# Queries and keys of an attention layer placed by 0/1 matrices instead of through DRAM

## What was changed

- Pieces are placed by matmuls with 0/1 matrices (`picks`, a new input) over 32 rows each, into PSUM, and copied from there by ScalarE into `qs` and `ks` (`stack`, `copy_stack`). The DRAM scratch and its loads are gone.
- A head has 64 rows: 48 of pieces, one for the shift (row 48; in the keys a one, added as the bias of the copy), and the others zero. Products run over all 128 rows.
- Stage one is reordered: chunk 0 is projected in one go, the binarized weights come later, and tables are loaded by chunk. The biases of the linear layers go in by two matmuls with ones, and the residual is added by VectorE straight from PSUM (`add_binarized`) in place of GpSimd.
- The maxima of items 0 and 1 and the shift row of item 0 are computed in stage one. Stage two begins with the scores.

```diff
-PAIR = 2 * STACK
-SHIFT = PAIR
-ROWS = PAIR + 2
+HALF = P // 2
+SHIFT = STACK
...
+PICK_Q, PICK_K = 0, 2
+PICKS = 6
+ONES_COLUMN = 6
+STACK_BANKS = [[(2, 4), (6, 0), (6, 0)], [(2, 4), (2, 4), (2, 4)]]
...
-def load_keys(sp, scratch, kept, c):
-
-    sp.wait_ge(kept["qk_out"][c][0], QK_STORED)
...
+def load_shift(nc, kept, n, rows, signal):
+
+    g, c = ITEMS[n]
     for half in range(2):
+        nc.sync.dma_start(f32(kept["qs"][HALF * half + SHIFT:HALF * half + SHIFT + 1, 2 * g:2 * g + 2, c * CW:c * CW + CW]),
+                          f32(rows[2 * half:2 * half + 2, :])).then_inc(signal, 16)
...
-def load_queries(sp, scratch, kept, c, half, pairs, arrived):
-
-    sp.wait_ge(kept["qk_out"][c][1 + half], QK_STORED)
-    sp.dma_start(f32(kept["qs"][STACK * half:STACK * half + STACK, pairs, c * CW:c * CW + CW]),
-                 scratch["q"][c, half].rearrange("p (d j) s -> (p d) j s", d=D)[:, pairs, :]).then_inc(arrived, 16)
...
+            def copy_stack(c, r):
+
+                cols = slice(c * CW, c * CW + CW)
+                for i in range(2):
+                    act.wait_ge(stack_ready, 2 * (NR * c + r) + i + 1)
+                    bank = STACK_BANKS[c][r][i]
+                    if r:
+                        first = P // 32 * (r - 1) + 2 * i
+                        nc.scalar.activation(qs[:, first:first + 2, cols], ps[:, bank:bank + 2, :], ACT.Copy)\
+                          .then_inc(stack_copied, 1)
+                        continue
+                    for half in range(2):
+                        rows = slice(HALF * half, HALF * half + HALF)
+                        nc.scalar.activation(ks[rows, half, 2 * i:2 * i + 2, cols], ps[rows, bank:bank + 2, :], ACT.Identity,
+                                             bias=bcol[rows, ONES_COLUMN:ONES_COLUMN + 1]).then_inc(stack_copied, 1)
...
             weights_hi()
             x_hi(0)
             more_weights()
+            act.wait_ge(bias_in, 16)
+            values(0)
+            picks_rounded()
+            hi_part(0, 0)
+            magnitudes()
+            hi_part(0, 1)
+            x_hi(1)
+            copy_stack(0, 0)
+            hi_part(0, 2)
+            copy_stack(0, 1)
+            values(1)
+            copy_stack(0, 2)
+            hi_part(1, 0)
+            values_by_key()
             binarized_hi()
-            act.wait_ge(const, CONSTS)
-            act.wait_ge(fixed, 7)
-            values(0)
-            hi_part(0, 0)
-            x_hi(1)
-            for r in range(1, NR):
-                hi_part(0, r)
-
-            act.wait_ge(w_lo, 2)
-            for h in range(2):
-                act.wait_ge(bin_ready, h + 1)
-                nc.scalar.activation(bin_rows[:, h, :], ps[:, BANK_P + h, :], ACT.Copy).then_inc(bin_copied, 1)
-            values_by_key(0)
-            values(1)
-            for r in range(NR):
-                hi_part(1, r)
-            values_by_key(1)
+            hi_part(1, 1)
+            copy_stack(1, 0)
+            hi_part(1, 2)
+            copy_stack(1, 1)
+            copy_stack(1, 2)
+            act.wait_ge(mt_ready, 1)
+            nc.scalar.activation(mt[:, :], ps[0:G, BANK_ROWS, :], ACT.Copy, scale=-1.0).then_inc(mt_done, 1)
...
+            def stack(c, r):
+
+                pe.wait_ge(ql_done, c * NR + r + 1)
+                if (c, r) == (0, 0):
+                    pe.wait_ge(pick_done, 1)
+                    pe.wait_ge(v_done, 1)
+                    pe.wait_ge(rope_done, 3 * 2)
+                elif (c, r) == (0, 1):
+                    pe.wait_ge(rope_done, 3 * NR)
+                    pe.wait_ge(xl_done, 2 * KE)
+                elif (c, r) == (0, 2):
+                    pe.wait_ge(stack_copied, stacks_copied(0, 1))
+                elif (c, r) == (1, 0):
+                    pe.wait_ge(vo_done, 1)
+                    pe.wait_ge(rope_done, 3 * NR + 3 * 2)
+                elif (c, r) == (1, 1):
+                    pe.wait_ge(stack_copied, stacks_copied(1, 0))
+                else:
+                    pe.wait_ge(stack_copied, stacks_copied(1, 1))
+                for piece, part in enumerate((qh, ql)):
+                    for i in (0, 1, 2, 3) if r else (0, 2, 1, 3):
+                        bank = STACK_BANKS[c][r][i // 2] + i % 2
+                        at = 32 * (i if r else i // 2)
+                        which = (PICK_Q if r else PICK_K + 2 * (i % 2)) + piece
+                        mm_ = nc.tensor.matmul(ps[:, bank, :], pick[at:at + 32, which, :], part[at:at + 32, c, r, :],
+                                               start=piece == 0, stop=piece == 1)
+                        if piece == 1 and i % 2:
+                            mm_.then_inc(stack_ready, 1)
...
+            def max_unit(i):
+
+                if i == 0:
+                    pe.wait_ge(zeroed_high, 1)
+                    pe.wait_ge(zeroed_low, 1)
+                    pe.wait_ge(rope_done, 3 * NR + 3 * NR)
+                elif i < ALONE:
+                    pe.wait_ge(max_done, i)
+                elif i == ALONE:
+                    pe.wait_ge(stack_copied, stacks_copied(1, 2))
+                else:
+                    pe.wait_ge(max_done, i - 1)
+                n, u, scores = early_unit(i)
+                unit_products(nc, kept, scores, n, u).then_inc(max_ready, 1)
...
-            pe.wait_ge(fixed, 5)
+            pe.wait_ge(fixed, 6)
             turn(0)
-            project(0, range(2))
+            project(0, range(6))
+            turn(1)
+            stack(0, 0)
+            stack(0, 1)
+            project(1, range(2))
+            stack(0, 2)
+            project(1, range(2, 4))
+            turn_values()
             turn_weights()
-            project(0, range(2, 4))
-            turn(1)
-            project(0, range(4, 6))
-            pe.wait_ge(w_hi, 3 + KE)
-            pe.wait_ge(w_lo, 2 + KE)
-            for t in range(TC):
-                binarized(0, t)
-            turn_values(0)
-            project(1, range(6))
+            project(1, range(4, 6))
+            stack(1, 0)
+            binarized(0, 0)
+            binarized(0, 1)
+            max_unit(0)
+            stack(1, 1)
+            max_unit(1)
+            binarized(0, 2)
+            max_unit(2)
+            binarized(0, 3)
+            max_unit(3)
+            stack(1, 2)
+            max_unit(4)
             binarized(1, 0)
+            max_unit(5)
             binarized(1, 1)
-            turn_values(1)
-
-            pe.wait_ge(qk_in[0], QK_LOADS)
-            pe.wait_ge(rope_done, NC * 3 * NR)
-            for i, u, scores in first_maxima():
-                if i >= 2:
-                    pe.wait_ge(max_done, i - 1)
-                unit_products(nc, kept, scores, 0, u).then_inc(max_ready, 1)
-
-                if i in BINARIZED_BEHIND:
-                    binarized(1, BINARIZED_BEHIND[i])
+            max_unit(6)
+            max_unit(7)
+            max_unit(8)
+            max_rows()
+            binarized(1, 2)
+            max_unit(9)
+            max_unit(10)
+            binarized(1, 3)
+            for i in range(11, len(EARLY_UNITS)):
+                max_unit(i)
...
-            def add_binarized(h):
-                dve.wait_ge(bin_ready, 2 + h + 1)
-                t = TC + 2 * h
-                nc.vector.tensor_tensor(x1[:, t:t + 2, :], ps[:, BANK_P + h, :].rearrange("p (t e) -> p t e", e=E),
-                                        x1[:, t:t + 2, :], ALU.add)
...
+            def add_binarized(c, h):
+                dve.wait_ge(bin_ready, 2 * c + h + 1)
+                nc.vector.tensor_tensor(x1[:, TC * c + 2 * h:TC * c + 2 * h + 2, :],
+                                        ps[:, BANK_BIN + h, :].rearrange("p (t e) -> p t e", e=E),
+                                        xb[:, c, 2 * h:2 * h + 2, :], ALU.add).then_inc(bin_added, 1)
...
     qs, ks, identb, future = (kept[m] for m in ("qs", "ks", "identb", "future"))
     g, (qt, pair, k0, width) = ITEMS[n][0], u
     diagonal = k0 + width == (qt + 1) * P
-    one_bank = diagonal and 2 * width <= CW
     for half in range(2):
-        mm_ = nc.tensor.matmul(scores[:, half, :], qs[0:PAIR, 2 * g + pair, qt * P:qt * P + P],
-                               ks[0:PAIR, half, g, k0:k0 + width],
-                               start=not (one_bank and half), stop=not diagonal)
-        if diagonal and not one_bank:
+        mm_ = nc.tensor.matmul(scores[:, half, :], qs[:, 2 * g + pair, qt * P:qt * P + P],
+                               ks[:, half, g, k0:k0 + width], start=True, stop=not diagonal)
+    if diagonal:
+        for half in range(2):
             mm_ = nc.tensor.matmul(scores[:, half, width - P:width], identb[:, :], future[:, :],
                                    start=False, stop=True)
-    if one_bank:
-        mm_ = nc.tensor.matmul(scores[:, :, width - P:width], identb[:, :],
-                               future[:, None, :].to_broadcast([P, 2, P]), start=False, stop=True)
     return mm_
...
-START_BLOCKS = 4
+START_BLOCKS = 0
```

(180 more changed lines are left out.)

187 lines of the change are left out of this document (79 added, 108 removed).

## What the kernel has to compute

```python
x = L0_attn_x                                   # 4 x 1024 x 256
xn = _layernorm(x)
x = x + attention(xn) + binarized_linear(xn)    # 16 heads of 16 columns, 4 KV heads, rotary, causal
xn = _layernorm(x)
x = x + gated_cumulative_mean(xn) + quantized_gelu_ffn(xn)   # 256 -> 2 x 1024; 256 -> 2048
...
q = _apply_rope(q, cos, sin)
k = _apply_rope(k, cos, sin)
...
scores = jnp.einsum('bhqd,bhkd->bhqk', q, k)
scores = jnp.where(causal[None, None, :, :], -jnp.inf, scores)
attn = jax.nn.softmax(scores / sqrt(D), axis=-1)
out = jnp.einsum('bhqk,bhkd->bhqd', attn, v)
```

## Baseline

| | before |
|---|---|
| time, median of 3 runs | 365.87 us (365.63 to 386.43) |
| span of the profiled execution, slowest core | 363.5 us (358.7 to 363.5 over the cores) |
| TensorE busy | 316.7 us, 87% |
| VectorE busy | 256.0 us, 70% |
| ScalarE busy | 177.8 us, 49% |
| GpSimd busy | 154.3 us, 42% |
| DMA | 24.03 MB in 14618 packets |
| HBM written | 4.52 MB |

### Profiler output for the unedited kernel

How to read it: one execution, slowest core, us unless ns; L and a number is a source line. 1 busy time by engine, 2 the same in 40 slices (tenths; PEclk the granted TensorE clock), 3 DMA queues, 4 the chain that set the end, 5 groups by cost and what they waited for, 6 DMA issues and landing times. The chain is left out here.

```text
span 363.5 us, 4743 instructions; the slowest of 8 cores (358.7 to 363.5 us)
## 1 busy us (share of the span) xinstructions
PE 316.7 (87%) x1758; PEld 221.3 (61%) x1758; DVE 256.0 (70%) x326; ACT 177.8 (49%) x331; POOL 154.3 (42%) x130
## 2 busy tenths in 40 slices
PE   0777888999999999799998857998799977999995
PEld 0457766655545645445444525886678766888884
DVE  6967856669896776953535989699969999931113
ACT  1415110434577775656967732654389913364221
POOL 7135610011432503603312763659544746675430
PEclk9998965569999999969999985999999998999999
DMA  7926798900000101002220201224131110002001
GB/s 196 203 71 171 188 258 212 240 33 1 4 0 22 38 2 59 0 2 60 57 62 0 60 0 52 65 58 104 50 81 57 53 65 2 0 0 60 0 2 58
DMA packets 14618, 24.03 MB, mean 66 GB/s; under 512 B 2770, under 2 KB 5842, under 8 KB 14594
## 3 DMA queue, kind: packets, MB, share of 16 engines
q1 hardware_dynamic: 14596, 23.74, 24.6%
HBM read 19.21 MB, written 4.52 MB: 65 GB/s over the span
## 5 line engine op out<-in xcount | busy, mean ns | idle before, releaser
L586 DVE TENSOR_REDUCE kept_mx<-t_ps 128x2 f32<-128x1024 f32 x64 | 62.9, 1019 | 23.0 <-PE t_ps L568 20.8
L979 ACT ACTIVATE t_pr<-t_ps 128x512 f32<-128x512 f32 (+3 forms) x128 | 49.5, 438 | 45.2 <-PE t_ps L1066 44.0
L1066 PE MATMUL t_ps<-kept_qs,kept_ks 98*128 98x512 f32 (+3 forms) x192 | 63.1, 397 | 2.9 <-ACT t_pr L979 2.1
L568 PE MATMUL t_ps<-kept_ks,kept_qs 96*128 96x512 f32 (+3 forms) x176 | 60.6, 426 | 4.7 <-DVE kept_mx L586 4.4
L943 POOL TENSOR_SCALAR_AFFINE_SELECT t_pr<-t_pr 128x512 f32<-128x512 f32 x32 | 21.5, 672 | 100.3 <-ACT t_pr L979 100.3
L1066 PEld LDWEIGHTS t_ps<-kept_qs,kept_ks 98*128 98x128 f32 x192 | 36.0, 203 | 23.8 <-ACT t_pr L979 15.5
L568 PEld LDWEIGHTS t_ps<-kept_ks,kept_qs 96*128 96x128 f32 x176 | 35.0, 222 | 25.0 <-DVE kept_mx L586 18.2
L1264 POOL TENSOR_TENSOR b_fl<-b_gg,b_fh 128x512 fp32r<-128x512 f32 x23 | 34.9, 1516 | 29.9 <-ACT b_fh L1317 29.7
L976 ACT ACTIVATE t_pr<-t_ps,kept_prefix 128x512 f32<-128x512 f32 x64 | 39.3, 689 | 14.9 <-PE t_ps L1066 14.4
L1044 PE MATMUL t_ps<-t_pr,kept_vv 128*32 128x512 f32 (+3 forms) x384 | 42.6, 517 | 1.8 <-POOL t_pr L943 1.5
L1496 DVE TENSOR_TENSOR b_gg<-b_ps,b_gg 128x512 f32<-128x512 f32 x24 | 16.3, 678 | 35.0 <-ACT b_gg L1310 35.0
(11 more groups left out here) (223 smaller groups left out, 717.1 us busy)
## 6 DMA issues: line engine op xcount, KB each, us to landing
kept_qs<-q_scratch SPq DMA_DIRECT2D x4, 576.0 KB, 7.7
q_scratch<-a_qh SPq DMA_DIRECT2D x4, 512.0 KB, 5.5
early_stage<-in_w_swiglu SPq DMA_DIRECT2D x4, 512.0 KB, 3.9
early_stage<-in_gu_codes SPq DMA_DIRECT2D x8, 256.0 KB, 2.5
early_stage<-in_gu_scales SPq DMA_DIRECT2D x64, 32.0 KB, 2.1
kept_ks<-k_scratch SPq DMA_DIRECT2D x4, 384.0 KB, 5.9
a_xb<-in_x SPq DMA_DIRECT2D x2, 512.0 KB, 7.6
q_scratch<-a_ql SPq DMA_DIRECT2D x4, 256.0 KB, 5.7
```

Of the source, the lines that this page charges most:

```text
L568: mm_ = nc.tensor.matmul(scores[:, half, :], qs[0:PAIR, 2 * g + pair, qt * P:qt * P + P], ks[0:PAIR, half, g, k0:k0 + width], start=not (o ...
L586: return nc.vector.tensor_reduce(dst, scores, AX_X, ALU.max)
L979: nc.scalar.activation(pr[:, k % P_SLOTS, i, off:CW], ps[:, score_bank(G * k + i), off:CW], ACT.Exp, scale=float(D) ** -0.5).then_inc(exp_ ...
L1066: nc.tensor.matmul(ps[:, score_bank(u), off:CW], ks[0:ROWS, i % 2, g, kt * P:kt * P + P], qs[0:ROWS, 2 * g + i // 2, c * CW + off:c * CW + ...
```

## Measured

Change in run time: -0.49%.

The changed kernel took 364.8 us (median), the one before 366.5 us beside it: a ratio of 0.9951, 95% interval 0.9935 to 0.9968. It is faster by half a per cent, near the 364 us forecast.

A forecast was written before the change was run, and what follows sets the result against it. The prediction took a chain through several engines to bound the kernel where the change acts, with TensorE at half clock from about 50 to 77 us. Sum: 365.9 + 2 - 3.5, about 364 us, range 353 to 374.

The forecast's parts named there:

- clock term: TensorE up to about 77 us: the 9 us at half clock shrink by up to 4 us; 3.5 us counted.
- The end of stage one: Stage one ends near 67 us; attention starts near 68.5 us with both items' maxima done.
- The 48 placing matmuls: Added on TensorE inside the chain rotate, split, place, evict: about 0.23 us each in steady flow, 11 us.
- the maxima behind them: VectorE after the last query stack at 53 us: ten maxima and two additions need 12 us more, with hand-offs until near 67.
- The evictions: 16 copies of 1024 columns on ScalarE, inside the chain, each as long as two of 512 columns (1.08 us): 17 us.
- The round trip's price: First maxima wait 1.71 us for queries returning from DRAM; the change removes the round trip and a 3.52 us wait before the first rotation.
- the prediction's 1 us: Attention starts 1 us late, near 68.5 us; with five score blocks not yet issued, 2 us behind.
- the later attention and the last stage stay: After the start of attention and its clock gain, later attention and the last stage keep their times.
- a denser stage: Denser stage one may let TensorE's clock be full from about 68.5 us, shrinking the half-clock time by up to 4 us.

## Afterwards

### Why the prediction was right in its number, and where its steps were not

**The main cause.** The change moved the time by only 0.5% (366.5 to 364.8 us) because two effects of its parts nearly cancel. Products over 128 rows in place of 96 and 98 went with a full TensorE clock for longer (0.98 of full speed from 140 to 175 us, 0.91 before): put alone into the kernel before, with the unused rows cleared by DMA, they brought the mean over the cores from 361.9 to 358.3 us. The rest of the change, the placing by matrices and the new order of stage one, gave 2.5 us back: the changed kernel's mean is 360.8 us, in executions of another time. It was not taken apart piece by piece, but ScalarE's chain of evictions (the copies of the placed pieces out of PSUM) is as large as that: with half of chunk 1's evictions on VectorE the mean was 358.5 us (two executions), and the last maximum of item 1 ended at 66.0 us in place of 68.1. That the changed kernel still does not lose to the 128 rows alone is the spread: the slowest core counts, and the cores lie 4.6 us apart in the changed kernel, 8.1 us in the one before, and 9.2 us in the one before with 128 rows, whose time of 364.0 us cannot be told from 364.8. The number of the prediction came out near by luck: its clock term was 2 us too large where it stood, and the time that it missed there was won in a stretch that it left unchanged.

**The end of stage one: right within 1 us.** The prediction let the last maxima end near 67 us and attention start near 68.5 us; in the mean they end at 68.1 and it starts at 68.4 us. What lay between was off in places. In the mean the projections ended at 40.8 us, not 39, chunk 1's key stack was copied at 46.5 us, not 44, and its last query stack at 54.7, not 53; the maxima behind them took 13.4 us where 14 were forecast. The 48 placing matmuls were put at 0.23 us each, 11 us, from a steady row of 128-row products. They cost less: on one core four with different row groups and their four low pieces took 0.7 us together (48.91 to 49.59), and the eight for the keys, in two row groups, 1.1 us (43.02 to 44.15), some 5 us for all six stacks. Matmuls over 32 rows each ran side by side: against 0.23 us each the stacks over four row groups were 2.7 times as fast. The Trainium skill states this in "TensorE: Matmul & The Clock Gate", Part 3: Packing small matmuls: small matmuls can run concurrently in different 32x32 tiles of the array, and four of 32 rows and 512 columns ran 3.07 times as fast. The trace agrees in kind. The evictions were sized well, 17 us forecast and 16.8 measured; that moving half of chunk 1's to VectorE brought the last maximum forward by 2.1 us shows that they are what hurt.

**The round trip's price: right in sign, and it was spent at once.** The first maximum started 2.0 us earlier with the round trip and the wait for tables gone. By the last maximum of item 1 the changed kernel was 1.2 us late, as the prediction's 1 us.

**The gain from the clock: near in size, wrong in place and in cause.** The prediction counted 3.5 us from a full clock between 68 and 77 us. The clock was full there, but the time from the last maximum of item 1 to item 2's shift row went from 22.5 to 22.2 us, with five more score blocks in it, about 1.2 us at 0.25 us each. So the term of 3.5 us was worth about 1.5 us. At full clock TensorE waited for VectorE's maxima there: on the slowest core it was busy for 3.0 of the 5 us from 65 us on, and VectorE for 4.1. The step "the later attention and the last stage stay" failed: between the shift rows of items 2 and 5 the time fell from 75.1 to 72.5 us. In that stretch the kernel before fell to half clock behind a wait of 2.2 us for VectorE, and on the changed one's cores the fall was half as long or did not come (0.95 or 1.00 from 140 to 175 us, 0.90 on seven of eight cores before). The cause was forecast as a denser stage; the runs showed the rows: the kernel before with 128 rows took 72.8 us (rows cleared by GpSimd) and 73.0 us (by DMA) in this stretch, and the changed kernel with 113 rows 73.8 us. The order of products and masks alone brought about 1 us.

**What was left out.** The prediction spoke of one time for all cores. The metric takes the slowest, and a change that takes DRAM traffic out of a stage may change the spread more than the mean: 1.0 us of the 1.8 us gained is mean, the rest spread. And from item 5's shift row to the end 0.6 us of the lead were lost again in the profiled executions, all of it in stage three (141.4 us in place of 140.7); why stays open.

### What to carry to other kernels

Before a round trip through DRAM is replaced by matmuls into PSUM, price the evictions before the matmuls: they were 16.8 us on one engine inside a chain, where the matmuls took 5 us, and splitting a part of them over two engines brought the last maximum forward by 2.1 us. Test the cheap parts of a compound change alone: here the padding to 128 rows, a few lines, brought 3.6 us in the mean over the cores, and the whole change 1.0 us. Where the slowest core is the metric, look at the mean and the spread of the cores separately.

### What the runs showed of the hardware

- In these kernels the number of rows of a product shows in TensorE's granted clock. The same wait of 2.2 us on core 4 was followed by half clock (1.2 GHz) with products over 96 and 98 rows and over 113 rows, and by full clock (2.4 GHz) with 128 rows in two kernels. It is no law for every core: the changed kernel had a short fall on five cores too, and its clock from 140 to 175 us is 0.97 and not 1.00. From 45 to 80 us the changed kernel had 0.90 with 113 rows as with 128. The Trainium skill ("TensorE: Matmul & The Clock Gate", Part 1: The HAM clock gate) has the clock set by how busy the engine has recently been; here the clock behind waits of the same length also differed with the rows.
- Four VectorE instructions took 5.26 us in place of 1.98 beside a memory clear of 3.54 us on GpSimd, and with a DMA in place of the clear they took 1.98 us again. The Trainium skill ("GPSIMD Engine Reference", Specifications) names SBUF interfaces that GpSimd shares with VectorE, with contention for VectorE instructions in a 2-port mode or with two SBUF inputs. The trace shows the contention, and not the mode that these four ran in.
- An eviction of 64 rows on ScalarE was no cheaper than one of 128: four of 64x1024, with a bias, took 4.52 us, and two of 128x1024, without one, 1.94 us. So a key stack cost more than twice a query stack for the same number of elements. How much of that is the bias no run shows.
